# Preparing the first causal tiles inside the merged pipeline, and spreading the last tile's expert products over four causal steps

**Trace summary.** How to read it: one execution, slowest core, us unless ns; L and a number is a source line. 1 busy time by engine, 2 the same in 40 slices (tenths; PEclk the granted TensorE clock), 3 DMA queues, 4 the chain that set the end, 5 groups by cost and what they waited for, 6 DMA issues and landing times.

```text
span 765.1 us, 16575 instructions
## 1 busy us (share of the span) xinstructions
PE 703.8 (92%) x5985; PEld 479.8 (63%) x5986; DVE 417.0 (55%) x910; ACT 272.4 (36%) x573; POOL 350.4 (46%) x593
## 2 busy tenths in 40 slices
PE   6778999999999999977899999988899999999992
PEld 2556666666666665533577777765457777777771
DVE  3366777777777776634678777664612222222220
ACT  1324444444444443421555566544011111111110
POOL 5554565567666553324344554333033443443431
PEclk8978999999999999999999999999999999999997
DMA  8500000000000000002067760000111111111110
GB/s 222 156 8 9 8 9 14 11 8 9 2 3 1 3 1 2 2 1 88 27 215 217 225 203 28 29 29 29 52 36 42 37 48 48 40 49 47 36 40 7
DMA packets 28053, 39.09 MB, mean 51 GB/s; under 512 B 5645, under 2 KB 21134, under 8 KB 27984
## 3 DMA queue, kind: packets, MB, share of 16 engines
q1 hardware_dynamic: 23088, 27.14, 11.6%
q0 software_dynamic: 4080, 10.23, 4.8%
q10 hardware_dynamic: 816, 0.79, 0.3%
HBM read 31.72 MB, written 7.21 MB: 51 GB/s over the span
## 4 chain that ended last, share of the span: by engine, by line
PE 79%; ACT 6%; DVE 6%; POOL 5%; issue 2%; DMA 1%; SPq 0%; DVEq 0%; POOLq 0%; ACTq 0%
PE PS L612 29%; PE PS L953 14%; PE PS L968 8%; PE PS L817 5%; POOL v_all L535 4%; PE PS L606 4%; PE PS L623 3%; PE PS L695 2%; PE PS L840 2%; PE PS L764 2%; ACT v_all L1153 2%; PE PS L984 2%; PE PS L722 2%; PE PS L663 1%; PE PS L686 1%
## 5 line engine op out<-in xcount | busy, mean ns | idle before, releaser
L612 PE MATMUL PS<-W 128*128 128x512 f32 (+3 forms) x712 | 208.7, 436 | 9.9 <-ACT W L1006 4.7
L612 PEld LDWEIGHTS PS<-W 128*128 128x128 f32 x712 | 115.0, 197 | 72.9 <-issue 48.1
L953 PE MATMUL PS<-W,late 128*128 x368 | 116.5, 460 | 1.8 <-DVE late L1613 1.8
L1006 ACT ACTIVATE W<-PS 128x256 f32<-128x256 f32 (+3 forms) x162 | 60.1, 383 | 106.5 <-PE PS L606 51.4
L953 PEld LDWEIGHTS PS<-W,late 128*128 128x128 f32 x368 | 68.0, 190 | 32.8 <-issue 2.2
L565 POOL DMA_INDIRECT out<-v_all,si x23 | 23.4, 1019 | 81.4 <-DVE v_all L1590 81.4
L442 POOL TENSOR_TENSOR rs<-rs,neghalf 128x1 f32<-128x1 f32 x96 | 54.6, 569 | 8.0
L424 POOL TENSOR_SCALAR rs<-mv 128x1 f32<-128x1 f32 x80 | 18.4, 230 | 83.8 <-DVE mv L1231 82.3
L529 POOL TENSOR_TENSOR pad<-late 128x256 f32<-128x256 f32 x32 | 22.7, 729 | 70.5 <-DVE late L1487 70.5
L1605 DVE TENSOR_TENSOR v_all<-PS,v_all 128x704 f32<-128x704 f32 x23 | 20.5, 892 | 57.6 <-PE PS L953 57.6
L612 PE MATMUL PS<-causal 128*128 128x256 f32 (+1 forms) x128 | 47.8, 497 | 0.5 <-ACT causal L1006 0.5
(11 more groups left out here) (178 smaller groups left out, 1264.2 us busy)
## 6 DMA issues: line engine op xcount, KB each, us to landing
W<-in_gateT SPq DMA_DIRECT2D x8, 704.0 KB, 4.7
W<-in_upT SPq DMA_DIRECT2D x8, 704.0 KB, 6.0
W<-in_downT SPq DMA_DIRECT2D x8, 448.0 KB, 8.1
W<-in_L_ffn_We SPq DMA_DIRECT2D x8, 256.0 KB, 6.3
W<-in_downT SPq DMA_DIRECT2D x8, 256.0 KB, 6.9
h_rows<-h SPq DMA_DIRECT2D x16, 128.0 KB, 1.8
W<-W SPq DMA_DIRECT2D x64, 2.0 KB
xn_rows<-causal SPq DMA_DIRECT2D x8, 128.0 KB, 1.7
```

Of the source, the lines that this page charges most:

```text
L612: ins = pe.matmul(dst, a, b, start=n == 0, stop=n == len(lhsT) - 1)
L953: ins = pe.matmul(PS[:, 1 + 2 * half + n, 0:IH], xsT[u][:, k, :], w, start=k == 0, stop=k == KD - 1)
L1006: act.activation(dst, src, ACT.Copy, **k).then_inc(s[sem], 1)
```

**Old kernel.**

- time, median of 3 (range): 769.06 us (768.26 to 771.65)
- the profiled execution: its time, its span: 766.78 us, 765.1 us
- TensorE busy (matmul): 703.8 us, 92%
- VectorE, ScalarE, GpSimd busy: 417.0, 272.4, 350.4 us
- TensorE's share of the chain that ended last: 79%
- mean granted TensorE clock: 0.972

**Computes.**

```python
h = word_emb[ids] + pos_emb + type_emb[types]; h = layernorm(h) * gamma + beta
# part A: attention within a sequence, softmax over the queries
n = layernorm(h); S = (n @ wq) @ (n @ wk).T * 128 ** -0.5
h = h + (softmax(S, axis=queries) - eye) @ (n @ wv_stoch)
# part B: attention of the 16 heads within one token, then 8 dense experts (part C)
x = layernorm(h); a = rmsnorm(x)
q = a @ Wq + bq; k, v = split((a @ Wdown + bdown) @ Wup + bup)
x = x + softmax(q @ k.T / 4) @ v @ Wo + bo          # over heads
g = rmsnorm(x); gate = softmax(g @ Wg + bg)
h = h + x + sum(gate[e] * (g @ We[e]) for e in range(8))
# part D: causal attention with rotary embedding, 16 heads of 16
n = layernorm(h); q, k, v = rope(n @ Wq.T), rope(n @ Wk.T), n @ Wv.T
h = h + causal_softmax(q @ k.T / 4) @ v @ Wo.T
# part F: one of 8 experts (argmax of the router), silu(x @ gate.T) * (x @ up.T) @ down.T
```

**Modification.** B is 16, so `i == B - 2` is step 14 of the merged pipeline. Tiles 0 and 1 of the causal part get their norm, projections and rotation in steps 14 and 15, and tile 0 its scores in step 16. `step_ab(17)` and causal steps 0 to 3 are gone; one step, `step_d3`, stands between step 16 and causal step 4. The products of tile 14's third and fourth expert pair stand in `step_d3`, and those of tile 15 one each in causal steps 4 to 7, where the transpose into b6 (`evicted_T`) stands behind them. The merged pipeline has its own copies of the buffers `xn`, `xT`, `eT`, `o_sb`, `oT`. On the other engines the matching instructions move along. Loads of expert weights 0 and 1 are issued in steps 4 and 5 of the causal part, the others from step 8.

The buffers, and when the expert weights are loaded (SyncE):

```diff
     o_sb = carve(7, (D,))
     oT = carve(7, (KD, P))
-    eT = [carve(7, (KD, P)), carve(5, (KD, P))]
+    eT = carve(7, (KD, P))
+    xn0 = [carve(5, (D,)) for _ in range(2)]
+    xT0 = [carve(5, (KD, P)) for _ in range(2)]
+    eT0 = [carve(5, (KD, P)) for _ in range(2)]
+    o_sb0 = carve(5, (D,))
+    oT0 = carve(5, (KD, P))
+    square = carve(5, (D,))
 
     causal = sb("causal", [P, KD * 3 * D + 2 * HD + 5 * D])
     kept = [0]
@@ -317,6 +323,7 @@
...
-        sp.wait_ge(s["c_acc"], B)
-        load_gate_up(0)
-        load_down(0)
...
         for i in range(B + 4):
             step_d(i)
-            if 1 <= i - 3 < E:
-                load_gate_up(i - 3)
-            if 1 <= i - 3 < E - 1:
-                load_down(i - 3)
+            if i == 4:
+                sp.wait_ge(s["b_o"], B)
+            if i == 8:
+                sp.wait_ge(s["c_acc"], B)
+            e = i - 4 if i < 6 else i - 6 if i >= 8 else None
+            if e is not None and 0 <= e < E:
+                load_gate_up(e)
+            if e is not None and 0 <= e < E - 1:
+                load_down(e)
         sp.wait_ge(s["e_lgs"], B)
         sp.wait_ge(s["h_upd"], B)
         load_down(E - 1)
```

GpSimd: `rotated`, `selects`, `first_half` and `second_half` are what stood in its steps before, as functions:

```diff
+                first_half(w)
+            if i == B - 3:
+                rstd("d0", 0, 0, 1e-5)
+                rstd("d0", 1, 1, 1e-5)
+            if i == B - 2:
+                rstd("d0", 0, 2, 1e-5)
+            if i == B:
+                selects(0)
+            if i in (B - 2, B - 1, B):
+                rotated(i + 2 - B)
+            if i in (B - 2, B - 1):
+                rstd("d0", (i + 5 - B) % 2, i + 5 - B, 1e-5)
...
+            if i == B:
+                rstd("d0", 1, 5, 1e-5)
...
-            if w is not None:
-                pool.wait_ge(s["c_s"], 3 * w + 3)
-                pool.wait_ge(s["c_y"], 4 * w + 4)
-                pool.tensor_tensor(h[:, w, :], h[:, w, :], acc[w % 2], ALU.add).then_inc(s["c_acc"], 1)
+            if w is not None and i < B:
+                second_half(w)
...
+        def step_d3():
+            rstd("d0", 0, 6, 1e-5)
+            selects(1)
+            rotated(3)
+            second_half(B - 2)
```

TensorE, the merged steps (`scores`, `heads_T`, `attended` and the like are what stood in `step_d`, as functions; `queries_keys(t, bank)` is the product "d_qk", `queries_T` and `keys_T` are `heads_T` into "h_QT" and "h_KT"):

```diff
+            if i == B - 2:
+                pe.wait_ge(s["masks"], 8)
+                pe.wait_ge(s["prep"], 4)
+                pe.wait_ge(s["w1_in"], 16 * 8)
+                pe.wait_ge(s["b_exp"], 2 * i)
+                xn_T(0, b2[:, 0:D])
+            if i == B - 1:
+                pe.wait_ge(s["b_exp"], 2 * i)
+                xn_T(1, b2[:, 0:D])
+                queries_T(0, b0)
+                keys_T(0, b3)
...
+            if i in (B - 2, B - 1):
+                values(i + 2 - B, b2[:, D:2 * D])
+                queries_keys(i + 2 - B, b1)
+            if i == B:
+                first_scores(0)
...
                 normed_T()
+            if i == B:
+                pe.wait_ge(s["b_OT"], B)
+                xn_T(2, b4[:, 0:D])
...
+                if i in (B - 2, B - 1):
+                    x = i + 2 - B
+                    pe.wait_ge(s["d_xT"], x + 1)
+                    pe.wait_ge(s["d_vf"], x + 1)
+                    pe.wait_ge(s["d_rot"], 3 * x + 3)
+                if i == B - 1:
+                    pe.wait_ge(s["h_qTs"], 1)
+                    pe.wait_ge(s["h_kTs"], 1)
...
-            if w is not None:
-                experts(2)
+            if w is not None and i < B:
+                experts(w, 2)
             if u is not None:
                 pe.wait_ge(s["b_oTs"], u + 1)
-                product(b5[:, D:2 * D], kt(oT), kt(w_o0), "b_Wo")
+                product(b5[:, D:2 * D], kt(oT0), kt(w_o0), "b_Wo")
+            if i == B:
+                pe.wait_ge(s["c_xT"], B - 1)
+                pe.wait_ge(s["c_lb"], B - 1)
+                with_maxima_T(0)
+                queries_keys(2, b4)
+                second_scores(0)
...
-            if w is not None:
-                experts(3)
+            if w is not None and i < B:
+                experts(w, 3)
+            if i == B:
+                pe.wait_ge(s["b_x3"], B)
+                values(2, b5[:, 0:D])
+                pe.wait_ge(s["c_es"], 4 * B - 4)
+                queries_T(1, b6)
+                pe.wait_ge(s["h_qMs"], 1)
+                keys_T(1, b7)
+                pe.wait_ge(s["d_vf"], 3)
+                xn_T(3, b5[:, D:2 * D])
```

TensorE, the step in between and the causal steps:

```diff
+        def evicted_T(u, i):
+            pe.wait_ge(s["h_OTs"], u + 1)
+            pe.wait_ge(s["h_qTs"], min(i - 1, B))
+            if due(u - 1):
+                pe.wait_ge(s["e_lgs"], u - 1)
+            transpose(b6, ots, 4, "h_OTT")
+
+        def step_d3():
+            values(3, b5[:, 0:D])
+            pe.wait_ge(s["d_rot"], 9)
+            attended(0)
+            first_scores(1)
+            experts(B - 2, 2)
+            pe.wait_ge(s["b_x3"], B)
+            transpose(b7[:, D:2 * D], x3[(B - 1) % 2], KD, "c_T")
+            pe.wait_ge(s["d_vf"], 4)
+            xn_T(4, b5[:, D:2 * D])
+            pe.wait_ge(s["c_xT"], B)
+            with_maxima_T(1)
+            pe.wait_ge(s["h_OTs"], 1)
+            queries_keys(3, b4)
+            pe.wait_ge(s["c_y"], 4 * (B - 2) + 2)
+            transpose(b6, ots, 4, "h_OTT")
+            second_scores(1)
+            pe.wait_ge(s["h_o"], 1)
+            experts(B - 2, 3)
+            transpose(b5, o_sb, KD, "h_oT")
+            pe.wait_ge(s["h_qMs"], 2)
+            product(b7[:, D:D + E], kt(eT0[(B - 1) % 2]), kt(w_g), "c_lg")
+            pe.wait_ge(s["h_oTs"], 1)
+            pe.wait_ge(s["d_xT"], 5)
+            product(b5[:, D:2 * D], kt(oT), kt(w_o1), "h_Wo")
+            pe.wait_ge(s["c_y"], 4 * (B - 1))
+            queries_T(2, b6)
+            pe.wait_ge(s["c_lb"], B)
+            keys_T(2, b7)
...
+                first_scores(r)
+            if i < 8:
+                experts(B - 1, i - 4)
...
-            if u is not None:
-                pe.wait_ge(s["h_OTs"], u + 1)
-                pe.wait_ge(s["h_qTs"], min(i - 1, B))
-                if due(u - 1):
-                    pe.wait_ge(s["e_lgs"], u - 1)
-                transpose(b6, ots, 4, "h_OTT")
+            if u is not None and i >= 8:
+                evicted_T(u, i)
             if i + 1 < B:
-                xn_T(i + 1)
+                pe.wait_ge(s["d_vf"], i + 1)
+                xn_T(i + 1, b5[:, D:2 * D])
             if t is not None:
-                if due(3 * t):
-                    pe.wait_ge(s["d_rot"], 3 * t)
-                if due(t - 2):
-                    pe.wait_ge(s["h_OTs"], t - 2)
-                product(b4, kt(xT[t % 2]), kt(w_qk1), "d_qk")
+                pe.wait_ge(s["d_rot"], 3 * t)
+                pe.wait_ge(s["h_OTs"], t - 2)
+                queries_keys(t, b4)
             if r is not None:
-                pe.wait_ge(s["h_max"], r + 1)
-                pe.wait_ge(s["h_kTs"], r + 1)
-                heads_T(b7, pad[r % 2][:, 0], "h_QM")
+                with_maxima_T(r)
+            if i < 8:
+                if i < 6:
+                    pe.wait_ge(s["c_es"], 4 * (B - 1) + 2 * (i - 3))
+                else:
+                    pe.wait_ge(s["c_y"], 4 * (B - 1) + 2 * (i - 5))
+                evicted_T(u, i)
             if i == B + 2:
                 idle(4, b7)
             if u is not None:
...
         for i in range(-3, B + 1):
             step_ab(i)
-        pe.wait_ge(s["masks"], 8)
-        pe.wait_ge(s["prep"], 4)
-        pe.wait_ge(s["w1_in"], 16 * 8)
-        xn_T(0)
-        step_d(0)
-        step_ab(B + 1)
-        for i in range(1, B + 4):
+        step_d3()
+        for i in range(4, B + 4):
             step_d(i)
```

ScalarE:

```diff
+        def step_d3():
+            attended_out(0)
+            values_out(3, b5[:, 0:D])
+            act.wait_ge(s["c_T"], B)
+            copy(eT0[(B - 1) % 2].rearrange("p k t -> p (k t)"), b7[:, D:2 * D], "c_xT")
+            xn_T_out(4, b5[:, D:2 * D])
+            with_maxima_out(1)
+            causal_exponentials(1)
+            output_T_out(0)
+            gates(B - 1)
...
+            if i < 6:
+                by_gates(B - 1, i - 4)
             if i + 1 < B:
-                xn_T_out(i + 1)
+                xn_T_out(i + 1, b5[:, D:2 * D])
```

VectorE:

```diff
+            if i == B - 2:
+                xn_of(0)
+                stats_of(2)
+                xn_of(1)
...
+            if i == B - 1:
+                queries_out(0, b0)
+                keys_out(0, b3)
...
+            if i in (B - 2, B - 1):
+                rotations(i + 2 - B, b1)
+            if i == B:
+                causal_maxima(0)
...
-            if w is not None:
...
+            if i in (B - 2, B - 1):
+                xn_of(i + 4 - B)
+                stats_of(i + 5 - B)
+            if w is not None and i < B:
+                third_pair(w)
...
+            if i == B:
+                rotations(2, b4)
+            if w is not None and i < B:
+                fourth_pair(w)
+            if i == B - 3:
+                stats_of(0)
+                stats_of(1)
+            if i == B:
+                queries_out(1, b6)
```

(203 more changed lines are left out.)

297 lines of the change are left out of this document (129 added, 168 removed).

**Forecast.** TensorE was taken to bound the kernel on both sides of the hand-over. Of 13.3 us lost there, 0.9, 3.6 and 2.5 us were kept or added, leaving 6.3 us gained: 769.1 becomes 762.8 us, range 758.5 to 767.5.

**Effect.** The edit cost 1.2% of the run time.

| | before | after |
|---|---|---|
| time, median (range) | 768.66 us (765.35 to 771.65), 4 runs | 778.22 us (777.63 to 778.54), 4 runs |
| ratio, 95% interval | | 1.0125 (1.0082 to 1.0167) |
| span of the profiled execution | 765.1 us | 775.9 us |
| TensorE busy | 703.8 us | 713.3 us |
| mean granted TensorE clock | 0.972 | 0.954 |

The kernel became 9.6 us slower; 762.8 us had been forecast. Of the page of after: the busy time and instruction count of every engine, then TensorE's busy share by slice and its granted clock.

The account below looks back on a forecast made before the run.

Parts of the forecast that it names:

- 13.3 us lost at the hand-over: Between merged pipeline and full causal steps: 11.8 us TensorE idle plus about 1.5 us clock loss, the most the change could gain.
- TensorE bounds the kernel on both sides of the hand-over; the change removes no arithmetic.: TensorE busy 24.61 of 26.00 us before the hand-over and 9.83 of 10.00 us after; gain at most 13.3 us.
- 1.5 of the 13.3 us are lost to the clock, and they come back.: In the 50 us hand-over, a clock of 0.97 costs about 1.5 us, counted within the recoverable 13.3 us.
- A full pipeline still loses 0.9 us.: Loss kept in the 50 us stretch: a full pipeline still loses 1.7%, 0.9 us, subtracted from the gain.
- In causal steps 4 to 7 the division of the evicted heads is no longer covered, 0.9 us a step.: Uncovered reciprocal and multiply, 0.25 and 0.42 us, with hand-offs estimated at 0.9 us a step, 3.6 us subtracted.
- 2.5 us of waits are left in the two mixed steps between the pipelines.: The two mixed steps have no steady partner for every wait; an estimated 2.5 us remains, subtracted from the gain.
- the prediction's stretch of 50 us: From the merged pipeline's end to full causal steps: TensorE busy only 38.21 us of 50, at clock 0.97.
- The spreading of the expert products helps.: Last tile's four expert products leave their exposed chain, one into each of causal steps 4 to 7; no separate size.
- The later loads of expert weights change nothing.: Expert-weight loads end later in the causal steps, with about 100 us to spare before use; no effect claimed.
- The strongest way to the other side, 772.7 us: Mixed steps' fixed order makes TensorE wait as long as before; nothing recovered, four uncovered divisions add 3.6 us to 769.1.

**Why the prediction was wrong.**

The prediction said that the change recovers part of 13.3 us lost at the hand-over between the two pipelines and makes the kernel 6.3 us faster, 762.8 us. It became 9.6 us slower, 778.2 against 768.7 us (ratio 1.0125, 1.0082 to 1.0167).

The main cause is TensorE's clock. The early preparation of the first causal tiles leaves two waits on ScalarE, 2.68 us in merged step 16 and 1.74 us in the step in between, and behind them TensorE runs at half clock while it is busy, the first time for 9.9 us. The hand-over, cut at the same two places, went from 141.34 to 148.13 us, with the same matmuls, about the same idle time (15.1 and 15.8 us) and a granted clock of 0.93 instead of 0.99. The forecast gain did not come either, as the old waits were replaced by about as many new ones. With empty matmuls in six waits and nothing else changed, the clock was 1.00 there and the kernel took 768.45 us, 9.8 us less (ratio to before 1.0001); with them in the two long waits alone it took 768.88 us. With only ScalarE's order changed so that the two waits shrank to 0.79 and 0.24 us, it took 766.59 us.

Step by step:

- *TensorE bounds the kernel on both sides of the hand-over; the change removes no arithmetic.* Right: 5985 matmuls in both. That was also the weakness of the sum: it took the duration of a matmul as fixed.
- *1.5 of the 13.3 us are lost to the clock, and they come back.* This is the step that failed and that made the kernel slower. The loss to the clock in the hand-over, estimated from the granted clock, grew from between 1 and 2 us to about 10 us. The prediction used the clock only as something that the old waits had cost, and did not ask what the new ones would cost.
- *A full pipeline still loses 0.9 us.* Small, and about right for what it says, but the merged steps 14 and 15 were no full pipeline any more (see the mixed steps below). Beyond it, the causal steps from step 8 on take 10.56 instead of 10.47 us each, with a wait of 0.20 us for GpSimd's mask in each, 0.9 us together. It comes with the new order: with fillers or with ScalarE's order changed the same ten steps took 105.8 and 105.6 us, against 104.7 before, and 104.7 with the new buffers in the old order. Why the same order of instructions settles into two rhythms was not tried.
- *In causal steps 4 to 7 the division of the evicted heads is no longer covered, 0.9 us a step.* Right: the trace has four waits of 0.81 us there.
- *2.5 us of waits are left in the two mixed steps between the pipelines.* This term failed too, and it took the forecast gain. Step 16 holds 5.2 us of idle time and the step in between 2.0 us, 7.2 us instead of 2.5. Steps 14 and 15, which the sum left out, hold another 5.0 us (43.25 - 38.29) where they had 0.8 us before. That is 12.1 us in all. The early causal work shares banks with the merged pipeline's, so TensorE waits 0.92 and 1.13 us for the rotation before it may write the next scores, and 1.15 and 0.95 us for the third expert pair. With the four waits for the division, 3.2 us, the new waits come to as much as the old ones: TensorE is idle 15.8 against 15.1 us in the whole hand-over, of which the prediction's stretch of 50 us held 11.8 us. So even at full clock the change gives next to nothing: with empty matmuls in the waits it took 768.45 us, as long as the kernel before. Only with the two long waits shortened by ScalarE's new order did it end just below, at 766.59 us (ratio to before 0.9981, 0.9965 to 0.9998).
- *The spreading of the expert products helps.* Right in its direction, and it was not priced by itself: with all four back in one step and the rest of the change in place, the kernel took 781.21 us, 3.0 us more (four executions each, 779.12 to 783.50 against 777.63 to 778.54 us).
- *The later loads of expert weights change nothing.* Right, with some 70 us to spare and not 100: the transfers that the change delays end about 500 us, and the first expert product of the last part begins at 570.86 us. From the same product with the values (causal step 18) to the end both kernels take the same time, 235.4 and 235.7 us.
- *The strongest way to the other side, 772.7 us: as many waits in the mixed steps as before, and the divisions on top.* Its mechanism came true, as idle time was not reduced. It lacked the clock as well, and by it alone the 778.2 us would not have been reached.

Part of the difference between the two traces is not the change's. The compared executions are 3.4 us apart by merged step 1 already. The same instructions reached that point between 64.2 and 68.7 us in eight executions of eight kernels, late where the granted clock from 40 to 50 us was 0.53 to 0.57 and earlier where it was 0.78 to 0.83. The kernel before with nothing but the new buffers started as late (68.7 us) and still took 769.4 us in the median. So the traces account for 7.4 of the 9.6 us (10.8 - 3.4), and the other 2 us stay open.

**What to carry to other kernels.**

A wait of TensorE can have two prices: its own length, and what the clock does behind it. Here making two waits 3.4 us shorter made the hand-over 10.2 us and the kernel 11.6 us shorter (778.2 to 766.6). So where a reordering replaces old waits with new ones, look for the longest single waits in the new order as well as for the sum: the sum hardly changed here (15.1 and 15.8 us), the longest wait went from 1.72 to 2.68 us. It can be set by another engine's instruction that nobody needs yet, such as the two mask seeds ahead of a copy here. Where it can't be moved, a few empty matmuls into a free bank test whether the clock is the cause. And between two executions compare stretches cut at the same instruction, not the spans: 3.4 us of the 10.8 us between these two lay ahead of anything that the change touches in the order of work.

**What the runs showed of the hardware.**

- The granted clock was 0.50 for 9.9 us (356.4 to 366.3 us in the changed kernel), from the end of a single wait of 2.68 us on, although TensorE was idle for only 0.47 us once it had resumed. It ran the projection, the product with the values, the scores and most of an expert product before the clock rose. Behind the 1.74 us wait the clock was low for 3.4 us.
- The fall can come while TensorE is busy: 0.9 us after the end of the 1.74 us wait, and 2.3 us after the end of two waits of 0.81 us.
- Waits of 0.8 to 1.7 us are followed by a slow stretch in some places and executions and not in others: behind two of four equal waits of 0.81 us in the changed kernel, behind one of four with two waits filled, and behind two waits of about 1 us in step 15 in one of the six executions that prepare the causal tiles early (0.50 for 6.8 us there). In the kernel before, a slow stretch of 3.4 us follows the wait of 1.72 us and none follows that of 1.47 us.
- A stream of matmuls at half clock did not always take twice the time: the product with the values takes 1.94 instead of 1.08 us, the scores 2.09 instead of 1.17 us.
- Empty matmuls kept the clock at 1.00 through a hand-over that still had 10.4 us of idle time (140.17 - 129.81).
